# Feature scores of random-feature attention: tiles kept split in on-chip memory, three 32-row products for each head instead of one 72-row product over stacks built through DRAM

## Chip, cores and metric

The kernel runs on all 8 cores of one Trainium2 chip. Each core computes one sequence of 512 tokens, with the same program and no traffic between cores. The metric is device time in microseconds (us) of the slowest core. The time shown for the kernel before is the median of three runs.

## The reference, cut to what matters

One decoder layer: a windowed attention with random features, an mLSTM cross attention over a context, and a gated mixture of eight experts. The change touches only the attention. With 16 heads of width 16 and 24 random features for each head (`M = 24`):

```python
q_prime, q_ls = _sb_features(q, proj, is_query=True)      # exp(x . proj - |x|^2/2 - max) + 1e-4
k_prime, k_ls = _sb_features(k, proj, is_query=False)
...
g_scores  = einsum('bhmd,bhnd->bhmn', q_prime, k_prime) * SCALE + mask   # "feature scores"
global_qk = where(g_scores <= 0, 0.0, g_scores)
l_scores  = einsum('bhmd,bhnd->bhmn', q, k) * SCALE + mask
...
local_score = softmax(l_scores - log_norm) - global_qk * g_prime_scale
out = einsum('bhmn,bhnd->bhmd', local_score, v) + global_out * g_prime_scale
```

The mask keeps a window of 128 earlier positions, so a chunk of 128 queries needs the keys of its own chunk and of the one before it.

## The kernel before, in words

Tokens are cut into four chunks of 128 (`c` = 0 to 3). For each chunk the 16 heads are worked in eight pairs (`u` = 0 to 7). A chunk is a loop of `STEPS = 11` steps `s`, written out by hand on every engine; each engine (TensorE, VectorE, ScalarE, GpSimd) runs its own list in order and waits on semaphores. At step `s` TensorE emits, in this order:

- `scores(c+1, s)`: a mask product over 512 columns (L1477) and two 80-row products of queries and keys (L1482), into bank A.
- `feature_scores(c, s)`: two products of the features (L1493), into bank B. The first two pairs of a chunk are done ahead, at steps 8 and 9 of the chunk before.
- `turn_probs(c, s-2)`: the transposes of the probabilities (L1503), four 128x128 blocks (two for chunk 0), into bank C.
- `probs_times_v(c, s-3)`: the probabilities times the values (L1514), plain float32, into bank D. The output has 32 rows: it lies at partitions `MP*q` to `MP*q+32` with `q = h % HG`, so a head uses one of four column strips of the array.

Between them lie the turns of features (L1459), sums of features (L1468), the turn of the chunk's output (L1524, which waits for a ScalarE copy of bank D, L936), the part of keys beyond the window (L1532, L1542), the output projection (L1556) and, in chunk 3, the gates of the next stage (L1567, L1574). A product of plain float32 operands (L1514, L1542, L1574 and others) appears in the trace as two records; the transposes and the products of split tiles appear as one. VectorE takes the row maxima (`maxima`, L1082), and turns each feature score into a weight (`features_part`, L1107). ScalarE takes the exponentials (L787) and copies the turned probabilities (L923). GpSimd adds the two parts (L720).

Feature scores need float32 accuracy from single-pass products, so each feature tile is split into a high and a low part (ScalarE L777, VectorE L1069), and a score is high x high + low x high + high x low. The kernel before makes this one product by stacking the three terms along the rows: 3 x 24 = 72 rows. Building the stacks needs data to change partitions, and that goes through DRAM: `store_features(c)` on the SyncE queue writes the split tiles (L515, two transfers), and `load_features(c, half)` reads them back in six transfers for each half of the heads (L528). TensorE waits for each half at its first pair. The same queue also carries the stacks of queries and keys (`load_dots`, L508), the context and the expert weights.

After attention come the mLSTM (a long chain on VectorE and ScalarE) and the experts, in which TensorE multiplies without a pause (L1704, L1724: 128-row products of split tiles); the bias of the second layer is a product with 8 rows (L1648).

Of the kernel before, what the change touches and what calls it, by code (L numbers as in the profile page):

```python
# [6 lines left out]
F32 = mybir.dt.float32  # L7
# [6 lines left out]
P = 128  # L14
L = 512
# [218 lines left out]
def decoder_kernel(nc, x, ctx, wqkv, bqkv, proj, wo, bo, igk, igb, fgk, fgb, onw, wg, bg, w1, b1, w2, b2, out):  # L234
    assert 4 * PCOLS == H * 2 * P and 2 * PCOLS == NT * H * MP
    qk_dram = nc.dram_tensor("qk_dram", [NT, 2, 4, P, P], F32, kind="Internal").ap()
    f_dram = nc.dram_tensor("f_dram", [2, 2, 2, NG, P, P], F32, kind="Internal").ap()

    with ExitStack() as stack:
# [13 lines left out]
        qkv_cleared, stacks_cleared = sem("qkv_cleared"), sem("stacks_cleared")  # L253
# [8 lines left out]
        f_stored = sem("f_stored")  # L262
        qs_loaded, fs_loaded = ([sem("%s_loaded%d" % (n, i)) for i in range(2)] for n in ("qs", "fs"))
# [97 lines left out]
        split1 = [sb("split1_%d" % i, [P, 2 * PCOLS], F32R) for i in range(3)]  # L361
        with ExitStack() as early:
            E1 = early.enter_context(nc.sbuf_tensor("E1", [P, H, 2, P], F32))
            GP = early.enter_context(nc.sbuf_tensor("GP", [P, 2, 2, 2, 2, P], F32))
        hidr = sb("hidr", [P, RING, 2, L], F32R)
# [5 lines left out]
        ks, kfs = (split0[0:n, i, :, :].rearrange("p w (h s n) -> p (w h) s n", h=HP, s=2)  # L371
                   for i, n in ((0, QROWS), (1, FROWS)))
        qs, qfs = (split1[i][0:n, :].rearrange("p (h n) -> p h n", h=H) for i, n in ((0, QROWS), (1, FROWS)))
        fhl = split1[2][:, :].rearrange("p (w s g n) -> p w s g n", w=2, s=2, g=NG)
# [8 lines left out]
        xT_n = E0_row[:, 6 * L:8 * L].rearrange("p (k n) -> p k n", k=KC)  # L383
# [12 lines left out]
        def slots(c):  # L396

            return 1 if c == 0 else 2

# [74 lines left out]
        def buffer_free(eng, e, j):  # L474

            if e >= EARLY:
                u = max(i for i, unit in enumerate(UNITS) if unit[0] == e - 2)
                eng.wait_ge(down_full, FIRST_STEP[u] + unit_steps(u))
            elif e == 0 and j < KC:
                wait_full(eng, "s", NT - 1, HP - 1)  # L480
            elif e == 0 or j < KC:
                wait_full(eng, "sg", NT - 1, HP - 1)
            else:
                eng.wait_ge(f_stored, 32 * NT)
                wait_full(eng, "pv", NT - 1)
# [4 lines left out]
        def _(sp):  # L490
# [21 lines left out]
            def store_features(c):  # L512
                wait_evac(sp, "kfT", c)
                for w in range(2):
                    sp.dma_start(f_dram[c % 2, w, :, :, :, :].rearrange("s g p n -> p (s g) n"),  # L515
                                 fhl[:, w, :, :, :].rearrange("p s g n -> p (s g) n").bitcast(F32)).then_inc(f_stored, 16)

            def load_features(c, half):

                if half == 0:  # L520
                    sp.wait_ge(f_stored, 32 * (c + 1))
                if c:
                    wait_full(sp, "sg", c - 1, H // 4 * (half + 1) - 1)
                hs = slice(HP * half, HP * (half + 1))
                gr = slice(NG // 2 * half, NG // 2 * (half + 1))
                for w, dst, srcs in ((0, qfs[:, hs, :], (0, 1, 0)), (1, kfs[:, hs, c % 2, :], (0, 0, 1))):
                    for r, s in enumerate(srcs):
                        sp.dma_start(dst[M * r:M * r + M, :, :].bitcast(F32),  # L528
                                     f_dram[c % 2, w, s, gr, :, :].rearrange("g (h m) n -> m (g h) n", m=MP)[0:M, :, :])\
                          .then_inc(fs_loaded[half], 16)  # L530

# [16 lines left out]
            for t in range(NT):  # L548
                wait_evac(sp, "qkT", t)
                sp.dma_start(qk_dram[t, :, :, :, :].rearrange("s j p n -> p (s j) n"),  # L550
                             qkhl[:, t % 2, :, :, :].rearrange("p s j n -> p (s j) n").bitcast(F32)).then_inc(qk_stored[t], 16)
                if t == 1:
                    sp.wait_ge(stacks_cleared, 4)
                    load_dots(0, 0)
                    load_dots(0, 1)
# [4 lines left out]
            store_features(0)  # L560
            load_features(0, 0)
            load_features(0, 1)
# [30 lines left out]
        def _(pool):  # L593
# [120 lines left out]
            for c in range(NT):  # L714
                for u in range(HP):
# [3 lines left out]
                    e = E2[c % 2][:, 2 * u:2 * u + 2, 0:slots(c), :]  # L719
# [17 lines left out]
        def _(act):  # L737
# [4 lines left out]
            def clear(dst, n):  # L742

                nc.scalar.activation(dst, ident[0:n, :].unsqueeze(1).to_broadcast([n, dst.shape[1], P]), ACT.Copy, scale=0.0)\
                  .then_inc(stacks_cleared, 1)
# [23 lines left out]
            def features_high(c, w):  # L769
# [3 lines left out]
                if w == 0 and c:  # L773
                    act.wait_ge(f_stored, 32 * c)
                if w == 0 and c >= 2:
                    nc.scalar.activation(qf32, src, ACT.Copy)
                nc.scalar.activation(fhl[:, w, 0, :, :], src, ACT.Copy).then_inc(fh_ready, 1)  # L777

            def scores_exp(c, u):
# [4 lines left out]
                for i in range(2):  # L784
                    h = 2 * u + i
# [9 lines left out]
            def copy_ctx(t):  # L795
                wait_full(act, "cxT", t)
# [82 lines left out]
            clear(kfs.rearrange("p h s n -> p (h s) n"), FROWS)  # L879
# [84 lines left out]
        def _(dve):  # L964
# [101 lines left out]
            def features_low(c, w):  # L1066
                name = ("qfT", "kfT")[w]
                dve.wait_ge(fh_ready, 2 * c + w + 1)
                nc.vector.tensor_tensor(fhl[:, w, 1, :, :], bank(name, c)[:, :].rearrange("p (g n) -> p g n", g=NG),  # L1069
                                        fhl[:, w, 0, :, :].bitcast(F32), ALU.subtract).then_inc(evac_of(name, c), 1)  # L1070
# [8 lines left out]
            def maxima(c, u):  # L1079
                wait_full(dve, "s", c, u)  # L1080
                src = bank("s", c, u)[:, :].rearrange("p (h n) -> p h n", h=2)[:, :, 0:slots(c) * P]
                nc.vector.tensor_reduce(nmx[:, 2 * u:2 * u + 2], src, AX.X, ALU.max, negate=True).then_inc(nmx_ready, 1)  # L1082
# [17 lines left out]
            def features_part(c, u):  # L1100
# [3 lines left out]
                for i in range(2):  # L1104
                    h = 2 * u + i
# [292 lines left out]
        def _(pe):  # L1398
# [74 lines left out]
            def scores(c, u):  # L1473
# [6 lines left out]
                for i in range(2):  # L1480
                    h = 2 * u + i
# [5 lines left out]
            def feature_scores(c, u):  # L1487
                if u % (H // 4) == 0:
                    pe.wait_ge(fs_loaded[u // (H // 4)], 96 * (c + 1))
                dst = begin("sg", c, u)  # L1490
                for i in range(2):
                    h = 2 * u + i
                    ins = nc.tensor.matmul(dst[:, i * 256:(i + 1) * 256], qfs[:, h, :],  # L1493
                                           kfs[:, h, :, :].rearrange("p s n -> p (s n)"), start=True, stop=True)
                end(ins, "sg", c, u)

            def turn_probs(c, u):
                pe.wait_ge(p_ready, c * HP + u + 1)
                dst = begin("pT", c, u)
                for i in range(2):  # L1500
                    for k in range(slots(c)):
                        o = (i * slots(c) + k) * P
                        ins = nc.tensor.transpose(dst[:, o:o + P], E2[c % 2][:, 2 * u + i, k, :], ident[:, :])  # L1503
                end(ins, "pT", c, u)

            def probs_times_v(c, u):
                wait_evac(pe, "pT", c, u)
                dst = begin("pv", c) if u == 0 else bank("pv", c)
                for i in range(2):
                    h = 2 * u + i  # L1510
# [351 lines left out]
```

## Time and profile before

| what | value |
|---|---|
| device time, three runs | 420.92 us median (419.91 to 422.25) |
| profiled execution: span of the slowest core (core 3) | 417.3 us |
| its own time beside the span | not recorded; the median of the runs lies 3.6 us above the span |
| spans of the 8 cores | 408.7 to 417.3 us |
| TensorE busy | 352.8 us, 85% of the span |
| VectorE, ScalarE, GpSimd busy | 57%, 49%, 22% |
| feature stores to DRAM | 8 transfers of 512 KB |
| feature loads from DRAM | 48 transfers of 96 KB |

The span runs from a core's first to its last instruction. "PE" is TensorE's multiplications, "PEld" its weight loads, "PEclk" or "clock" the clock that the chip granted TensorE, as a share of 2.4 GHz: 1.00 is 2.4 GHz and 0.50 is 1.2 GHz. Attention, with which this text deals, lies between about 57 and 166 us on core 3.

### The profile page before, as it was taken

What the parts mean: (1) busy time and instruction counts of PE and PEld (TensorE: products, weight loads), DVE (VectorE), ACT (ScalarE), POOL (GpSimd) and SP (SyncE); (2) the same over time, 40 slices, a digit from 0 to 9 for tenths busy, and PEclk for the clock granted to TensorE, in tenths of its full rate; (3) what the DMA queues carried; (4) which work ended last, traced back from release to release, by engine and by line L of the source; (5) the groups of instructions that cost most, each with busy time, mean ns of one, the idle gap of its engine ahead of it and who ended that gap; (6) DMA issues with size and microseconds to landing.
All of it is one profiled execution on the core that took longest, in us unless ns stands there. A gap on an engine that the chain in (4) does not pass through costs nothing.

```text
span 417.3 us, 6114 instructions; the slowest of 8 cores (408.7 to 417.3 us)
## 1 busy us (share of the span) xinstructions
PE 352.8 (85%) x2203; PEld 294.9 (71%) x2203; DVE 236.6 (57%) x499; ACT 204.0 (49%) x445; POOL 91.3 (22%) x117
## 2 busy tenths in 40 slices
PE   0667838769899996885499979999999999999995
PEld 0246627457577574572499979999989888989984
DVE  2778865636636668259745654465374556455322
ACT  1431646627336443431365354677465656656432
POOL 2643452224334345345351100000000000000000
PEclk9989687968959998756689999999999999999999
DMA  6416679764453531022111000153233331500001
GB/s 166 106 55 161 171 160 140 175 99 130 113 150 92 148 124 55 0 77 76 50 50 52 3 0 2 52 151 110 93 103 101 90 113 52 151 2 0 2 1 52
DMA packets 48430, 35.75 MB, mean 86 GB/s; under 512 B 7560, under 2 KB 45968, under 8 KB 48400
## 3 DMA queue, kind: packets, MB, share of 16 engines
q1 hardware_dynamic: 48128, 34.57, 31.9%
q10 hardware_dynamic: 272, 0.79, 0.6%
q8 instruction: 18, 0.29, 0.3%
q14 instruction: 12, 0.10, 0.1%
HBM read 28.53 MB, written 6.82 MB: 85 GB/s over the span
## 4 chain that ended last, share of the span: by engine, by line
PE 66%; DVE 14%; DMA 9%; SPq 3%; issue 3%; ACT 3%; POOL 1%; POOLq 0%; ACTq 0%; DVEq 0%
PE bankA L1704 9%; PE bankB L1724 7%; PE bankC L1724 6%; PE bankC L1704 6%; PE bankB L1704 6%; PE bankE L1724 4%; PE bankD L1724 4%; DMA f_dram<-split 4%; DMA split<-f_dram 3%; PE bankD L1514 2%; PE bankC L1503 2%; DMA xh<-in_x 2%; PE bankB L1493 2%; PE bankD L1614 2%; SPq L528 2%
## 5 line engine op out<-in xcount | busy, mean ns | idle before, releaser
L1387 DVE TENSOR_TENSOR hidr<-kf,hidr 128x512 fp32r<-128x512 f32 x64 | 44.3, 691 | 88.3 <-ACT kf L953 88.0
L720 POOL TENSOR_TENSOR E<-E,GP 128x512 f32<-128x512 f32 (+1 forms) x32 | 37.1, 1161 | 70.3 <-DVE GP L1107 70.1
L1704 PE MATMUL bankA<-qkhl,split 128*128 128x512 f32 (+1 forms) x192 | 44.0, 367 | 0.0
L951 ACT ACTIVATE hidr<-bankA,b1p 128x512 fp32r<-128x512 f32 (+1 forms) x32 | 20.3, 635 | 37.3 <-PE bankA L1704 37.3
L923 ACT ACTIVATE GP<-bankC 128x512 f32<-128x512 f32 (+1 forms) x32 | 17.4, 544 | 39.6 <-PE bankC L1503 39.4
L1704 PEld LDWEIGHTS bankA<-qkhl,split 128*128 128x128 f32 x192 | 31.3, 189 | 4.9 <-issue 0.3
L1724 PE MATMUL bankB<-split,hidr 128*128 128x256 f32 x240 | 33.9, 282 | 0.7 <-DVE hidr L1387 0.7
L1724 PEld LDWEIGHTS bankB<-split,hidr 128*128 128x128 f32 x240 | 32.0, 189 | 3.4 <-DVE hidr L1387 1.4
L1724 PE MATMUL bankC<-split,hidr 128*128 128x256 f32 x240 | 33.9, 282 | 0.0
L1107 DVE SCALAR_TENSOR_TENSOR GP<-bankB,aa,win 128x256 f32<-128x256 f32 (+1 forms) x64 | 25.5, 442 | 9.9 <-PE bankB L1493 9.9
L1724 PEld LDWEIGHTS bankC<-split,hidr 128*128 128x128 f32 x240 | 31.0, 191 | 0.1
L1704 PE MATMUL bankB<-qkhl,split 128*128 128x256 f32 (+1 forms) x144 | 29.8, 352 | 1.1 <-DVE qkhl L1237 1.1
L1704 PE MATMUL bankC<-qkhl,split 128*128 128x256 f32 (+1 forms) x144 | 29.2, 346 | 0.0
L951 ACT ACTIVATE hidr<-bankC,b1p 128x256 fp32r<-128x256 f32 (+1 forms) x24 | 14.0, 582 | 27.4 <-PE bankC L1704 27.4
L1493 PE MATMUL bankB<-split,split 72*128 72x256 f32 x64 | 16.3, 342 | 13.0 <-DMA split<-f_dram 11.3
L1704 PEld LDWEIGHTS bankB<-qkhl,split 128*128 128x128 f32 x144 | 22.6, 200 | 4.5 <-issue 2.2
L787 ACT ACTIVATE E<-bankA,nmx 128x256 f32<-128x256 f32 x48 | 22.3, 474 | 7.0 <-DVE nmx L1082 6.8
L1704 PEld LDWEIGHTS bankC<-qkhl,split 128*128 128x128 f32 x144 | 22.2, 195 | 2.6 <-issue 0.3
L1493 PEld LDWEIGHTS bankB<-split,split 72*128 72x128 f32 x64 | 11.9, 228 | 15.3 <-DMA split<-f_dram 11.9
L1082 DVE TENSOR_REDUCE nmx<-bankA 128x2 f32<-128x512 f32 x24 | 16.4, 684 | 10.6 <-PE bankA L1482 10.5
L951 ACT ACTIVATE hidr<-bankB,b1p 128x256 fp32r<-128x256 f32 (+1 forms) x24 | 13.9, 580 | 16.7 <-PE bankB L1704 16.7
L1724 PEld LDWEIGHTS bankD<-split,hidr 128*128 128x128 f32 x144 | 20.1, 189 | 2.6 <-DVE hidr L1387 0.6
(293 smaller groups left out, 741.2 us busy)
## 6 DMA issues: line engine op xcount, KB each, us to landing
wraw<-in_w SPq DMA_DIRECT2D x16, 512.0 KB, 3.5
split<-f_dram SPq DMA_DIRECT2D x48, 96.0 KB
f_dram<-split SPq DMA_DIRECT2D x8, 512.0 KB, 4.9
qk_tm<-in_w SPq DMA_DIRECT2D x8, 512.0 KB, 3.4
wqkv_sb<-in_w SPq DMA_DIRECT2D x8, 512.0 KB, 4.3
split<-qk_dram SPq DMA_DIRECT2D x48, 64.0 KB, 3.3
qk_dram<-qkhl SPq DMA_DIRECT2D x4, 512.0 KB, 3.6
wqkv_sb<-in_wqkv ACTq DMA_DIRECT2D x1, 768.0 KB, 8.0
```

What stands on the lines that cost most here:

```text
L528: sp.dma_start(dst[M * r:M * r + M, :, :].bitcast(F32), f_dram[c % 2, w, s, gr, :, :].rearrange("g (h m) n -> m (g h) n", m=MP)[0:M, :, :])\
L720: nc.gpsimd.tensor_tensor(e, e, GW[:, u % 2, :, 0:slots(c), :], ALU.add).then_inc(p_ready, 1)
L787: ins = nc.scalar.activation(E2[c % 2][:, h, 0:slots(c), :], src[:, 0:slots(c), :], ACT.Exp, bias=nmx[:, h:h + 1], accum_out=sume[:, h:h + 1])
L923: nc.scalar.activation(PT[:, s % 2, :, 0:a, :], src, ACT.Copy).then_inc(evac_of("pT", c, s - 2), 1)
L951: nc.scalar.activation(hidr[:, n % RING, 0, i * w:(i + 1) * w], bank("up", n)[:, i * w:(i + 1) * w], ACT.Relu, bias=b1p[:, e, k:k + 1])
L1082: nc.vector.tensor_reduce(nmx[:, 2 * u:2 * u + 2], src, AX.X, ALU.max, negate=True).then_inc(nmx_ready, 1)
L1107: ins = nc.vector.scalar_tensor_tensor(GW[:, u % 2, i, 0:slots(c), :], src[:, 0:slots(c), :], aa[:, h:h + 1], win[:, c % 2:c % 2 + slots(c ...
L1387: nc.vector.tensor_tensor(hidr[:, n % RING, 1, :], hid[:, n % RING, :], hidr[:, n % RING, 0, :].bitcast(F32), ALU.subtract).then_inc(hid_s ...
L1493: ins = nc.tensor.matmul(dst[:, i * 256:(i + 1) * 256], qfs[:, h, :], kfs[:, h, :, :].rearrange("p s n -> p (s n)"), start=True, stop=True)
L1503: ins = nc.tensor.transpose(dst[:, o:o + P], E2[c % 2][:, 2 * u + i, k, :], ident[:, :])
L1704: ins = nc.tensor.matmul(dst[:, o:o + chunks * P], w1p[e % 2][w][:, c, k * P:(k + 1) * P], x3[s][:, c, tokens], start=m == 0, stop=m == le ...
L1724: ins = nc.tensor.matmul(dst, hidr[:, n % RING, s, o + t * P:o + (t + 1) * P], w2p[e % 2][w][:, k, :], start=k == 0 and m == 0 and t % 2 = ...
```

## The change

The stacks, the DRAM tensor and the transfers both ways are gone. The split tiles stay where ScalarE and VectorE write them: 128 partitions = 4 heads of a group x 32 (24 features and 8 zeros), for 4 groups. The keys of all four chunks are kept (`kft`, in the slot order 0, 2, 1, 3, so that the two chunks that a product needs can be read in the order of the mask), the queries in two buffers (`qft`). A head's score is three products over its own 32 partitions, which add up in the bank.

A pair of heads must then be such that both share a bank and the same 32 partitions. So the pairs are regrouped: pair `u` held heads `2u` and `2u+1`, and now holds `8*(u//4) + u%4` and that plus 4. All users of a pair follow (`head(u, i)`, `pair(u)`), the product with the values among them. Chunk 0 now multiplies only the 128 columns that it needs, where it multiplied 256. The transposed input `xT_n` gets a buffer of its own, the clearing of the key stack on ScalarE is dropped, and the SyncE queue waits in a few places for what the feature transfers implied before.

```diff
+        kft = split0[:, 1, :, :].rearrange("p s (g c n) -> p s g c n", g=NG, c=NT)
+        qft = split1[1][:, :].rearrange("p (i s g n) -> p i s g n", i=2, s=2, g=NG)
...
+        def head(u, i):
+            return HP * (u // HG) + u % HG + HG * i
+        def pair(u):
+            return slice(head(u, 0), head(u, 1) + 1, HG)
+        def keys_at(c):
+            return (0, 2, 1, 3)[c]
+        def keys_near(c):
+            return slice(keys_at(0), keys_at(0) + 1) if c == 0 else slice(*((0, 3, 2), (1, 3, 1), (1, 4, 2))[c - 1])
...
-            store_features(0)
-            load_features(0, 0)
-            load_features(0, 1)
             load_dots(1, 1)
...
-                store_features(c + 1)
-                load_features(c + 1, 0)
-                if c + 2 < NT:
                     load_dots(c + 2, 1)
-                load_features(c + 1, 1)
                 if c == 1:
+                    wait_full(sp, "v", NT - 1)
+                    wait_full(sp, "qkT", NT - 1)
+                    sp.wait_ge(sq_ready, NT)
...
-            clear(kfs.rearrange("p h s n -> p (h s) n"), FROWS)
...
             def feature_scores(c, u):
-                if u % (H // 4) == 0:
-                    pe.wait_ge(fs_loaded[u // (H // 4)], 96 * (c + 1))
+                if u == 0:
+                    wait_evac(pe, "qfT", c)
+                    wait_evac(pe, "kfT", c)
                 dst = begin("sg", c, u)
+                rows_ = slice(MP * (u % HG), MP * (u % HG) + MP)
                 for i in range(2):
-                    h = 2 * u + i
-                    ins = nc.tensor.matmul(dst[:, i * 256:(i + 1) * 256], qfs[:, h, :],
-                                           kfs[:, h, :, :].rearrange("p s n -> p (s n)"), start=True, stop=True)
+                    g = 2 * (u // HG) + i
+                    for n, (sq_, sk) in enumerate(((0, 0), (1, 0), (0, 1))):
+                        ins = nc.tensor.matmul(dst[:, i * 256:i * 256 + slots(c) * P], qft[rows_, c % 2, sq_, g, :],
+                                               kft[rows_, sk, g, keys_near(c), :], start=n == 0, stop=n == 2)
                 end(ins, "sg", c, u)
...
             def probs_times_v(c, u):
                 wait_evac(pe, "pT", c, u)
                 dst = begin("pv", c) if u == 0 else bank("pv", c)
                 for i in range(2):
-                    h = 2 * u + i
+                    h = head(u, i)
                     q = h % HG
```

## Rows read from the trace of the kernel before

**Rows 1.** Spans and granted clock of two of the cores.
```profile
core 3: 417.3 us, clock 0.906
core 5: 415.6 us, clock 0.909
```

**Rows 2.** Waits of TensorE, core 3, 57 to 128 us: total, times, longest.
```profile
PE bankB L1493 <- DMA split<-f_dram: 11.3, 3, 5.6
PE bankD L1524 <- ACT OTq L936: 1.6, 2, 0.8
...
PE bankA L1477 <- DMA split<-qk_dram: 0.3, 1, 0.3
```

**Rows 3.** Chain of waits, core 3, the second feature trip: start, duration, what.
```profile
73.64 5.85 DMA f_dram<-split
...
81.84 3.92 DMA split<-f_dram
85.80 0.80 PE bankB L1493 x2
```

**Rows 4.** Windows of core 3: length, busy time of each engine, PEclk, DMA share, GB/s.
```profile
57.20:62.80 5.60, 0.04 (x1) 0.00 (x0) 2.51 (x6) 1.02 (x4) 1.08 (x1) 0.62 0.70 150
62.80:68.60 5.80, 5.77 (x25) 5.58 (x26) 3.03 (x8) 3.52 (x13) 2.06 (x3) 0.50 1.12 130
68.60:81.90 13.30, 11.45 (x75) 7.46 (x73) 8.49 (x21) 9.56 (x35) 3.75 (x6) 0.99 0.86 167
...
85.80:95.90 10.10, 9.31 (x40) 7.52 (x41) 4.25 (x9) 4.81 (x17) 3.80 (x3) 0.50 0.42 68
...
113.20:126.70 13.50, 12.69 (x62) 10.92 (x63) 5.10 (x11) 4.57 (x16) 3.80 (x3) 0.50 0.48 127
```

**Rows 5.** Windows of core 5, chunk by chunk, from each chunk's first feature score.
```profile
64.60:87.70 23.10, 17.08 (x99) 12.90 (x99) 12.94 (x34) 13.14 (x46) 5.82 (x8) 0.87 0.99 155
87.70:115.30 27.60, 24.11 (x151) 18.05 (x151) 16.74 (x39) 14.51 (x46) 10.99 (x10) 0.82 0.52 113
115.30:139.40 24.10, 22.68 (x176) 17.08 (x176) 15.54 (x34) 14.58 (x46) 10.95 (x10) 1.00 0.61 151
139.40:162.80 23.40, 19.17 (x152) 14.10 (x150) 18.13 (x40) 9.54 (x18) 9.69 (x8) 0.92 0.33 103
```

**Rows 6.** Chain of waits, core 3, a step of chunk 2 and one of chunk 3.
```profile
134.91 0.24 PE bankA L1482 x2
135.14 0.24 PE bankB L1493 x2
135.39 0.44 PE bankC L1503 x4
135.83 0.57 PE bankD L1514 x8
...
142.94 0.43 PE bankB L1493 x2
```

**Rows 7.** Chain of waits, core 3: other products, of 64 and of 256 columns.
```profile
150.84 0.84 PE bankE L1542 x8
...
152.66 0.86 PE bankA L1574 x4
```

**Rows 8.** Chain of waits, core 3, experts: an 8-row product among 128-row ones.
```profile
266.40 1.42 PE bankC L1724 x12
267.81 0.62 PE bankD L1648 x2
268.44 1.58 PE bankB L1704 x12
...
271.44 1.38 PE bankC L1704 x12
```

**Rows 9.** Timeline of VectorE, core 3: start, duration, instruction, idle before and releaser.
```profile
82.77 0.69 DVE L1082 TENSOR_REDUCE nmx<-bankA 128x2 f32<-128x512 f32 x1
86.64 0.87 DVE L1107 SCALAR_TENSOR_TENSOR GP<-bankB,aa,win 128x256 f32<-128x256 f32 x2 [3.18 <-PE bankB L1493]
```

More of the change, by code:

```diff
@@ L261, in decoder_kernel @@
         qk_stored = [sem("qk_stored%d" % i) for i in range(NT)]
-        f_stored = sem("f_stored")
-        qs_loaded, fs_loaded = ([sem("%s_loaded%d" % (n, i)) for i in range(2)] for n in ("qs", "fs"))
+        qs_loaded = [sem("qs_loaded%d" % i) for i in range(2)]
         qf_exp, qf_ready, kf_sub, kf_exp, kf_ready = sem("qf_exp"), sem("qf_ready"), sem("kf_sub"), sem("kf_exp"), sem("kf_ready")
@@ L360, in decoder_kernel @@
         split0 = sb("split0", [P, 2, 2, 2 * PCOLS], F32R)
-        split1 = [sb("split1_%d" % i, [P, 2 * PCOLS], F32R) for i in range(3)]
+        split1 = [sb("split1_%d" % i, [P, 2 * PCOLS], F32R) for i in range(2)]
         with ExitStack() as early:
+            xT_n = early.enter_context(nc.sbuf_tensor("xT_n", [P, KC, L], F32))
+            pad_n = early.enter_context(nc.sbuf_tensor("pad_n", [P, KC, L], F32))
             E1 = early.enter_context(nc.sbuf_tensor("E1", [P, H, 2, P], F32))
             GP = early.enter_context(nc.sbuf_tensor("GP", [P, 2, 2, 2, 2, P], F32))
+        split1.append(sb("split1_2", [P, 2 * PCOLS], F32R))
         hidr = sb("hidr", [P, RING, 2, L], F32R)
@@ L510, in load_dots @@
                           .then_inc(qs_loaded[half], 16)
[L512 to L530, printed above, removed]
             sp.dma_start(xh[:, :, :], x[0, :, :].rearrange("(t p) d -> p t d", p=P)).then_inc(ln1_loaded, 16)
@@ L718, in _ @@
                     wait_evac(pool, "sg", c, u)
-                    e = E2[c % 2][:, 2 * u:2 * u + 2, 0:slots(c), :]
+                    e = E2[c % 2][:, pair(u), 0:slots(c), :]
                     nc.gpsimd.tensor_tensor(e, e, GW[:, u % 2, :, 0:slots(c), :], ALU.add).then_inc(p_ready, 1)
@@ L1068, in features_low @@
                 dve.wait_ge(fh_ready, 2 * c + w + 1)
-                nc.vector.tensor_tensor(fhl[:, w, 1, :, :], bank(name, c)[:, :].rearrange("p (g n) -> p g n", g=NG),
-                                        fhl[:, w, 0, :, :].bitcast(F32), ALU.subtract).then_inc(evac_of(name, c), 1)
+                high, low = ((kft[:, i, :, keys_at(c), :] if w else qft[:, c % 2, i, :, :]) for i in range(2))
+                nc.vector.tensor_tensor(low, bank(name, c)[:, :].rearrange("p (g n) -> p g n", g=NG),
+                                        high.bitcast(F32), ALU.subtract).then_inc(evac_of(name, c), 1)
             def denominator(c):
@@ L1081, in maxima @@
                 src = bank("s", c, u)[:, :].rearrange("p (h n) -> p h n", h=2)[:, :, 0:slots(c) * P]
-                nc.vector.tensor_reduce(nmx[:, 2 * u:2 * u + 2], src, AX.X, ALU.max, negate=True).then_inc(nmx_ready, 1)
+                nc.vector.tensor_reduce(nmx[:, pair(u)], src, AX.X, ALU.max, negate=True).then_inc(nmx_ready, 1)
             def scale_exponents(c):
@@ L1104, in features_part @@
                 for i in range(2):
-                    h = 2 * u + i
+                    h = head(u, i)
                     src = bank("sg", c, u)[:, i * 2 * P:(i + 1) * 2 * P].rearrange("p (s n) -> p s n", s=2)
@@ L1480, in scores @@
                 for i in range(2):
-                    h = 2 * u + i
+                    h = head(u, i)
                     ins = nc.tensor.matmul(dst[:, i * 256:(i + 1) * 256], qs[:, h, :],
@@ L1502, in turn_probs @@
                         o = (i * slots(c) + k) * P
-                        ins = nc.tensor.transpose(dst[:, o:o + P], E2[c % 2][:, 2 * u + i, k, :], ident[:, :])
+                        ins = nc.tensor.transpose(dst[:, o:o + P], E2[c % 2][:, head(u, i), k, :], ident[:, :])
                 end(ins, "pT", c, u)
@@ L1509, in probs_times_v @@
                 for i in range(2):
-                    h = 2 * u + i
+                    h = head(u, i)
                     q = h % HG
```

24 lines of the change are left out of this document (10 added, 14 removed).

## The prediction, made before the changed kernel was run

> **What bounds the kernel now.** I read the spans of the cores first, then TensorE's waits, the chain of waits, and last windows cut at the clock's edges. The spans [rows 1] show that the cores end within a few microseconds of each other, so what the slowest one gains is not what the program gains: core 3 sets the end, but core 5 is only 1.7 us behind.
>
> TensorE's waits [rows 2] hold one large entry in attention: three waits for the stacks, 11.3 us together. The chain [rows 3] shows such a trip: a store of 5.85 us, a load of 3.92 us, and issue time on the queue between them. TensorE stands still until 85.80 us. The windows [rows 4] show what follows. After each stop the granted clock is 0.50 (1.2 GHz): for 5.8 us after the first, 10.1 us after the second and 13.5 us after the third. TensorE is busy there for 5.77, 9.31 and 12.69 us, so half of that time, 2.9, 4.65 and 6.3 us, is what the lower clock costs. Core 5 has no low stretch after its third stop: its chunk 2 has clock 1.00 [rows 5]. So for core 5 there is less to win than for core 3.
>
> Between the stops TensorE is the bound. In chunk 2 of core 5 it is busy 22.68 of 24.10 us, while VectorE has 15.54 and ScalarE 14.58 [rows 5]. The chain of a step [rows 6] goes from one TensorE group to the next with nothing in between. What is added to TensorE there lengthens the time by as much; what is taken from the queue there gives nothing.
>
> **What it removes.** The trips go. Nothing takes the place of the last two waits: VectorE has its maxima done at 82.77 + 0.69 = 83.5 us and is then idle 3.18 us for the same score [rows 9]. By the code the feature tiles are split five steps before they are used. At the first stop TensorE can go on from 57.2 us, but it soon needs a ScalarE copy that follows two exponentials; I estimate 1.6 us of waiting there from ScalarE's 1.02 us of exponentials in that window [rows 4] and a copy behind them. The clock is then not lowered, I assume, since TensorE no longer stops for long. The freed queue only starts other transfers sooner; TensorE waits for one of them, the query stacks, for 0.3 us in all [rows 2]. The dropped clear of ScalarE lies in the prologue, in which TensorE waits for VectorE; I cost it, the new `xT_n` buffer and the new waits of the queue (for work long done) at nothing. If that cover were gone they would still be under 1 us.
>
> **What it adds: the products.** A pair had 2 products of 256 columns in 0.24 us, 0.12 each [rows 6], and gets 6. The experts' products of the same width, each with a weight load of its own and adding up in a bank, take 1.42 / 12 = 0.118 us [rows 8]. Six take 0.71 us: +0.47. In chunk 0 they have 128 columns. Below, the price is bounded by half of that (0.06 each), above by 0.118. Products of only 64 columns with 128 weight columns take 0.84 / 8 = 0.105 [rows 7], so the weight load sets the pace; I take 0.107: 0.64 us, +0.40.
>
> **The shape of the array.** No 32-row product of full width stands among these steps; the nearest are 8-row ones in the experts [rows 8]. Two records of 256 columns take 0.62 us there, where 256 columns of plain float32 take 0.86 / 4 = 0.215 us each [rows 7]: 0.19 us too much. The group behind them takes 1.58 us instead of 1.38: 0.20 more. So going to a narrow-row shape and back costs 0.39 us. The same is seen on leaving the 32-column products: two feature products take 0.43 behind them, 0.24 otherwise [rows 6]. The feature scores now lie between the 80-row products and the transposes: +0.39 us for a step of chunks 0 to 2. In chunk 3 most of them follow a strip-shaped product already, so I take +0.2. Bounds: 0 (if 32 rows are treated as 72 are) and 0.39; I take the upper one for chunks 0 to 2, since 8 rows are nearer to 32 than 72 are.
>
> **The lost pairing.** This is not written in the changed function. Each record of the value products (L1514) streams 128 columns of float32, which costs 0.44 / 4 = 0.11 us in the transposes [rows 6] and half of 0.215 in the gates, whose products are all in one strip of the array [rows 7]. Eight should take 0.86 us; they take 0.57, with some 0.1 for the change of shape in it [rows 6]. So two run at a time, which I read as the two heads of the pair: `2u` and `2u+1` lie in neighbouring column strips. The new pair has `h` and `h + 4`, the same strip, and must run one after the other: eight then take 0.86 + 0.1 us. I add 8 x 0.107 - 4 x 0.107 = 0.43 us a step, and 0.21 in chunk 0 with half the records. Bounds: 0 and 0.43.
>
> **The sum, on core 5**, with chunk 0 and the clock's part from the like windows of core 3.
> - Chunk 0, from 57.2 us to the next chunk's first feature score (28.6 us now). TensorE is busy 5.77 + 11.45 us; at the full clock that is 14.3. Added: 8 x 0.79 + 6 x 0.21 = 7.6. With 1.6 of waiting: 23.5 us. Change: -5.1.
> - Chunk 1 (27.6 us): the low stretch gives back 4.65, the third stop 1.8, small waits that the longer work covers 0.5. Added: 8 x 0.86 + 2 x 0.21 + 6 x 0.43 = 9.9. Change: +3.0.
> - Chunk 2 (24.1 us, no stop, full clock): 8 x 0.86 + 8 x 0.43 = 10.3, less 0.6 of waits covered. Change: +9.7.
> - Chunk 3 (23.4 us, TensorE busy 19.17): 8 x 0.47 + some 1.3 for shape + 8 x 0.43 = 8.5, and 0.8 for the last value products in the next stage. TensorE is idle for 4.2 us here, most of it behind VectorE's chain of gates at the end; that chain starts only some 3.7 us later (it hangs on a gate product and a feature score of the middle steps), while TensorE arrives there 6.5 us later, so I let all 4.2 be covered. Change: +5.1.
>
> Together -5.1 + 3.0 + 9.7 + 5.1 = +12.7 us. Core 5 then spans 415.6 + 12.7 = 428.3. Core 3, which also gets back its third low stretch (6.3), spans 417.3 + 12.7 - 6.3 = 423.7. So core 5, or a core like it, sets the end. The median of the runs is 3.6 us above the span of the profiled execution (420.9 against 417.3); with that, 428.3 + 3.6 = 432 us, 2.6% slower.
>
> **Rivals.**
> - *The two that run at a time are not the two heads* (but, say, the two records of one head). The regrouping then costs nothing: 24 x 0.43 + 8 x 0.21 = 12.0 us less on paper, 11 with what idle time comes back in chunk 3. 421 us, no change. For it: the rows don't name heads. Against: the gates' products, two records each, run one after another. Chance 0.14.
> - *The shape costs nothing*: neither the change of rows nor the strips have a price for these products. Left are the extra products, 24 x 0.47 + 8 x 0.40 = 14.5 us, while the stops and low stretches still go. 22 us of my 36 fall away, but some 5 of waiting comes back: 12.7 - 22 + 5 = -4 on core 5, 415.6 - 4 + 3.6 = 415 us, faster. This is the other side; it decides once what is added to a step of the later chunks is under about 0.8 us (I have 1.29). Against it stand the 0.19 and 0.20 us of the 8-row products. Chance 0.11.
> - *The clock still falls.* TensorE keeps short waits at each chunk's end (up to 0.8 us for a copy of the output, L1524 [rows 2]), next to a 1.6 us one at the start. For it: the third stop of core 3 was only 1.8 us (11.3 - 5.6 - 3.9) and was followed by 13.5 us at 0.50. Against: the like stop on core 5 was not. Two stretches like that of 10.1 us cost 4.65 each: 441 us. Chance 0.12.
> - *Weight loads show.* All products of a pair use one row strip. If a load can't pass under the product before it in the same strip, five loads of 0.107 us show in each step: 32 x 5 x 0.107 = 17 us, 449 us. Against it: the 1.42 / 12 of the experts, where loads and products share all rows and still take only 0.118 us [rows 8]. The Trainium skill ("TensorE: Matmul & The Clock Gate", Part 3, The mechanism) says that a weight load overlaps products in flight only when its row group is another one; by that this rival would be the forecast, and the 128-row rows here speak against it. Chance 0.05.
> - *As summed*: 0.58, between 425 and 440.
>
> **How the numbers follow.** A measurement of this kernel tells about 0.5% from no change, 2 us. Slower by more: the forecast, the clock, the loads and a little of the first rival, 0.77. Faster by more: the second rival and the lower edge of the first, 0.14. Within: 0.09. The range for 8 in 10 reaches from the first rival to the clock's: 420 to 442.
>
> **What would show it.** No wait of the feature scores on a transfer, and clock 1.00 from about 60 us to the end of chunk 2. Six records for a pair in 0.7 us, with some 0.2 us ahead of and behind them. The eight value records in 0.95 us instead of 0.57, none starting beside another. The third chunk some 34 us long on every core. I am wrong if value records still start in pairs, if the 32-row group costs like a 72-row one, or if the windows after chunk ends still show 0.50.

## The result and the profile after

The changed kernel takes **439.50 us** (median of five runs, 438.91 to 442.79) and the kernel before, on the same chip, 421.99 us (419.91 to 422.25). The ratio is 1.0437, with an interval from 1.0390 to 1.0484: slower by 4.4%. I had forecast 432 us in a range from 420 to 442. The sign and the range held; the median lies 7.5 us above the forecast, and that rest has one main cause, as will be seen. In some executions of any version the cores of one die run at a lower clock and the time is longer; the ratios leave these out.

The spans of the cores in the profiled execution, which took 442.79 us:

```profile
core 0: 441.1 us, clock 0.906
core 1: 427.4 us, clock 0.939
core 2: 427.4 us, clock 0.936
core 3: 434.2 us, clock 0.917
core 4: 427.9 us, clock 0.936
core 5: 432.3 us, clock 0.916
core 6: 426.3 us, clock 0.935
core 7: 435.3 us, clock 0.909
```

These are two groups. Four cores (1, 2, 4 and 6) span 426.3 to 427.9 us; I had worked out 428.3. The other four, at a lower mean clock, span 432.3 to 441.1 and set the end. Before, the cores lay within 408.7 to 417.3. The other four runs of the changed kernel look the same: in each, at least two cores lie above 432 us, and never are they the same set.

Head of the page of the changed kernel (core 0): the span and the transfers.

```profile
span 441.1 us, 6307 instructions; the slowest of 8 cores (426.3 to 441.1 us)
...
DMA packets 30319, 26.85 MB, mean 61 GB/s; under 512 B 6856, under 2 KB 27856, under 8 KB 30288
```

The change did what it says: 26.85 MB are moved, 35.75 before. TensorE's waits on core 3 from 57 to 170 us (waited for: total, times, longest):

```profile
PE bankD L1520 <- ACT OTq L928: 2.3, 3, 0.8
PE bankE L1407 <- ACT cxT L792: 1.9, 1, 1.9
...
```

The 11.3 us of waits for the stacks [rows 2] are gone and no transfer is in the list (what it holds beside these two is under 0.5 us). One wait of 1.9 us is left early in chunk 0, the one for which I had put 1.6; it is called the stop below. Now a step of chunk 2, from the chain of waits on core 3; it answers to [rows 6]:

```profile
136.65 0.99 PE bankD L1510 x8
137.64 0.43 PE bankA L1470
138.07 0.24 PE bankA L1475 x2
138.31 0.90 PE bankB L1489 x6
139.21 0.59 PE bankC L1499 x4
139.80 0.99 PE bankD L1510 x8
```

From one value product to the next are 3.15 us. Read it group by group against before: the feature scores take 0.90 us instead of 0.24, the transposes behind them 0.59 instead of 0.44, the eight value records 0.99 instead of 0.57. That is +1.23 us for a step, where I had 1.29.

The windows of core 4, chunk by chunk as in [rows 5] (length, busy time of each engine, granted clock, DMA share, GB/s):

```profile
58.30:84.00 25.70, 23.78 (x132) 18.17 (x131) 14.56 (x36) 13.96 (x50) 6.89 (x9) 0.87 0.23 60
84.00:117.10 33.10, 32.13 (x184) 24.63 (x183) 17.36 (x42) 14.30 (x46) 10.98 (x10) 0.90 0.15 43
117.10:150.10 33.00, 32.06 (x209) 24.67 (x208) 17.39 (x39) 14.52 (x46) 10.91 (x10) 1.00 0.04 15
150.10:177.00 26.90, 26.12 (x183) 20.26 (x182) 17.23 (x38) 9.43 (x17) 9.26 (x7) 1.00 0.24 79
```

The third chunk takes 33.0 us at full clock on this core and on every other (24.1 before), and TensorE is busy in 97% of it. Now the slowest core, 0, and a part of core 3's chunk 0 by itself:

```profile
59.40:93.40 34.00, 32.27 (x132) 23.73 (x131) 14.69 (x36) 14.05 (x50) 6.92 (x9) 0.60 0.17 45
93.40:131.00 37.60, 36.63 (x183) 27.64 (x182) 17.58 (x42) 14.39 (x46) 10.96 (x10) 0.77 0.11 31
```

```profile
62.00:86.00 24.00, 24.00 (x88) 17.56 (x87) 7.83 (x18) 9.72 (x35) 3.62 (x5) 0.51 0.06 17
```

The same 132 records of chunk 0 take 25.7 us on core 4 and 34.0 on core 0. On core 3 TensorE is busy for all 24.00 us from 62 to 86, without a gap, at a clock of 0.51. Before, the clock came back within 5.8 to 13.5 us of a stop [rows 4]. Here it stays at 1.2 GHz for 24 to 27 us on cores 0, 3, 5 and 7, and 7 us on the other four. In chunks 2 and 3 it is 1.00 on all eight cores, with the same 32-row products.

Where the fall lies against the stop tells the two groups apart. On cores 1, 2, 4 and 6 it lies inside the stop. On core 3 it comes 0.5 us after its end, and on cores 0, 5 and 7 0.5 to 1.4 us before it begins, in work without a gap. Core 7 (timeline of TensorE): the second group of feature products already takes 1.42 us instead of 0.88, and the stop comes behind it.

```profile
57.46 0.88 PE L1489 MATMUL bankB<-split,split 32*128 32x128 f32 x6
59.11 1.42 PE L1489 MATMUL bankB<-split,split 32*128 32x128 f32 x6
61.91 0.69 PE L1407 MATMUL bankE<-ident,sqt 128*128 128x128 f32 x2 [1.38 <-ACT cxT L792]
```

So on these three cores the stop can't be what lowered the clock. The question for the experiments: what keeps the clock down while TensorE hardly stops? And a second one: are the three prices of a step (products, shape, lost pairing) what I took them for?

### The profile page after: what moved, and what is told of

The parts are those of the page before. It is cut to its first block, busy times and chain, and to the rows that moved or that the text cites. A ratio compares the mean times of both kernels' runs of the same rounds, so it can differ in the third digit from the quotient of the medians.

```text
span 441.1 us, 6307 instructions; the slowest of 8 cores (426.3 to 441.1 us)
## 1 busy us (share of the span) xinstructions
PE 390.3 (88%) x2331; PEld 324.0 (73%) x2331; DVE 238.3 (54%) x499; ACT 199.7 (45%) x444; POOL 91.3 (21%) x117
## 2 busy tenths in 40 slices
DMA packets 30319, 26.85 MB, mean 61 GB/s; under 512 B 6856, under 2 KB 27856, under 8 KB 30288
## 4 chain that ended last, share of the span: by engine, by line
PE 78%; DVE 12%; SPq 2%; issue 2%; ACT 2%; DMA 1%; POOL 1%; POOLq 0%; ACTq 0%; DVEq 0%
PE bankA L1700 9%; PE bankB L1489 7%; PE bankD L1510 7%; PE bankB L1720 6%; PE bankC L1720 6%; PE bankC L1700 6%; PE bankB L1700 5%; PE bankC L1499 4%; PE bankE L1720 4%; PE bankD L1720 4%; PE bankE L1461 2%; PE bankA L1470 2%; PE bankA L1475 2%; PE bankD L1610 1%; DMA bo_bc<-in_bo 1%
## 5 line engine op out<-in xcount | busy, mean ns | idle before, releaser
L1380 DVE TENSOR_TENSOR hidr<-kf,hidr 128x512 fp32r<-128x512 f32 x64 | 44.2, 691 | 88.4 <-ACT kf L945 88.2
L1489 PE MATMUL bankB<-split,split 32*128 32x256 f32 (+1 forms) x192 | 35.9, 327 | 0.0
L1510 PE MATMUL bankD<-GP,v_tm 128*32 128x128 f32 x224 | 33.9, 297 | 0.0
L1489 PEld LDWEIGHTS bankB<-split,split 32*128 32x128 f32 x192 | 29.3, 219 | 6.0 <-issue 3.9
L1100 DVE SCALAR_TENSOR_TENSOR GP<-bankB,aa,win 128x256 f32<-128x256 f32 (+1 forms) x64 | 25.7, 444 | 12.1 <-PE bankB L1489 12.1
L1510 PEld LDWEIGHTS bankD<-GP,v_tm 128*32 128x32 f32 x224 | 23.5, 117 | 6.9 <-issue 5.7
L1700 PEld LDWEIGHTS bankB<-qkhl,split 128*128 128x128 f32 x144 | 22.6, 200 | 4.5 <-issue 2.2
```

Source lines behind the costliest of these rows:

```text
L1100: ins = nc.vector.scalar_tensor_tensor(GW[:, u % 2, i, 0:slots(c), :], src[:, 0:slots(c), :], aa[:, h:h + 1], win[:, c % 2:c % 2 + slots(c ...
L1380: nc.vector.tensor_tensor(hidr[:, n % RING, 1, :], hid[:, n % RING, :], hidr[:, n % RING, 0, :].bitcast(F32), ALU.subtract).then_inc(hid_s ...
L1489: ins = nc.tensor.matmul(dst[:, i * 256:i * 256 + slots(c) * P], qft[rows_, c % 2, sq_, g, :], kft[rows_, sk, g, keys_near(c), :], start=n ...
L1510: ins = nc.tensor.matmul(dst[MP * q:MP * q + MP, (h // HG) * P:(h // HG + 1) * P], v_tm[:, chunk, h, :], PT[:, u % 2, i, k, :], start=k == ...
L1700: ins = nc.tensor.matmul(dst[:, o:o + chunks * P], w1p[e % 2][w][:, c, k * P:(k + 1) * P], x3[s][:, c, tokens], start=m == 0, stop=m == le ...
```

## The experiments

Each run is compared with the kernel before on the same chip; that kernel took 421.3 to 422.0 us beside each group of runs, so times are also compared across groups. "Chunk 2" and the like are the stretches from one chunk's first feature score to the next's, read from the trace of the profiled execution. Two theories of the long stretch: **the stop** of 1.9 us lowers the clock, and by chance it comes back late; or **the narrow products**, of 32 rows, keep it down.

**1. The trips alone.** Features in place, but one product of 72 rows for a head, of the high tile, and the old pairs. It leaves out the low parts of the scores and multiplies the rows of several heads.

```diff
-                    for n, (sq_, sk) in enumerate(((0, 0), (1, 0), (0, 1))):
-                        ins = nc.tensor.matmul(dst[...], qft[rows_, c % 2, sq_, g, :], kft[rows_, sk, g, ...], start=n == 0, stop=n == 2)
+                    ins = nc.tensor.matmul(dst[...], qft[0:FROWS, c % 2, 0, g, :], kft[0:FROWS, ...], start=True, stop=True)
...
-            return HP * (u // HG) + u % HG + HG * i
+            return 2 * u + i
```

> The trips through DRAM go and nothing is added: the tiles stay in place, but a head's score is one 72-row product of 256 columns, as before, and the pairs are 2u and 2u+1, as before. Left out: the low parts, and the right rows (the product reads rows 0 to 71 of the group's high tile), so the values of the feature scores are others. My theory (what the trips and the clock behind them are worth): chunk 0 shrinks from 28.6 to some 19 us and chunk 1 from 27.4 to some 21, 16 us less on the slowest core, 404 to 408 us. Rival (little is won, the work behind the trips was bound by something else): above 415 us.

Measured: 403.82 us (402.73 to 405.85), ratio 0.9598 (0.9526 to 0.9669). Chunks 0 to 2 on core 4:

```profile
56.40:77.30 20.90, 15.99 (x101) 11.94 (x100) 13.84 (x35) 13.92 (x50) 7.04 (x9) 0.92 0.26 68
77.30:99.90 22.60, 19.94 (x152) 14.72 (x151) 16.47 (x41) 14.39 (x46) 10.99 (x10) 1.00 0.18 51
99.90:123.90 24.00, 22.56 (x177) 16.99 (x175) 16.85 (x39) 14.52 (x46) 10.92 (x10) 1.00 0.10 37
```

The trips and the low stretches behind them cost the kernel before 17 us. With them gone and little added the clock is 1.00 in chunks 1 and 2. In chunk 0 the stop is longer than in the changed kernel, 3.2 us on every core, and yet the low stretch lasts only 3 to 7 us. So the change gives up 439.5 - 403.8 = 36 us on TensorE to win 17.

**2. The regrouping alone**, in the kernel before: `head(u, i)` and `pair(u)` for all users of a pair; stacks and trips stay (and `xT_n` lies in another idle buffer).

```diff
             def probs_times_v(c, u):
...
-                    h = 2 * u + i
+                    h = head(u, i)
                     q = h % HG
```

> The kernel before with its stacks and trips, and only the pairs regrouped to h and h+4. My theory (two value products ran at a time because the heads of a pair lay in two column strips): eight value records take 0.95 us instead of 0.57, 12 us more work on TensorE of which up to 4 is covered: 430 to 434 us. Rival (the two that ran at a time were the two records of one head): 422 us, and the records still take 0.57.

Measured: 422.63 us, ratio 1.0052 (1.0013 to 1.0092). A step of chunk 2 from the chain of core 1:

```profile
128.66 0.24 PE bankB L1500 x2
128.91 0.44 PE bankC L1510 x4
129.35 0.99 PE bankD L1521 x8
```

Eight value records take 0.99 us and not 0.57, with nothing else of the step changed: the two that ran at a time were the two heads of the pair. Chunk 2 takes 27.0 us on every core instead of 24.1. Yet the total hardly moved, and I had expected 430 to 434 us. TensorE's waits on core 1 tell a part of why:

```profile
PE bankB L1500 <- DMA split<-f_dram: 8.8, 2, 5.0
```

Two waits are left of three. The longer steps give the second half of chunk 2's features time to arrive, and with the third wait goes the third low stretch, which cost cores 3, 6 and 7 of the kernel before 5.5 us in chunk 2 (29.6 against 24.1). These were the three longest. The other five did get longer in the profiled execution, by 1.7 to 4.7 us (core 0 from 410.5 to 414.7), but they had not set the end. A part of the work that is added ahead of a late transfer was thus covered by the trips. In the changed kernel nothing covers it.

**3. Strips apart.** In the changed kernel the second head of a pair gets its output in the strip two further, so that the heads of a pair are in different column strips again; VectorE reads the output in three pieces for it.

```diff
-                    q = h % HG
+                    q = (h % HG + 2 * i) % HG
```

> The changed kernel, but the value products of the second head of a pair go to a column strip two further on, so that a pair has two strips again; VectorE reads the output back in three pieces instead of one. My theory: the eight value records take 0.57 us again, 10 to 12 us less than the changed kernel: 428 us. Rival (pairing is not the cause): 440 us.

Measured: 438.72 us (438.18 to 440.40), ratio 1.0427 (1.0354 to 1.0501). Core 5, chunks 0 to 2:

```profile
55.90:90.50 34.60, 32.70 (x131) 22.93 (x130) 15.29 (x39) 13.85 (x50) 6.90 (x9) 0.57 0.17 44
90.50:123.30 32.80, 32.01 (x184) 23.73 (x183) 16.65 (x40) 14.39 (x46) 10.97 (x10) 0.78 0.12 32
123.30:152.90 29.60, 28.64 (x209) 21.23 (x208) 17.46 (x41) 14.48 (x46) 10.96 (x10) 1.00 0.07 29
```

Chunk 2 falls from 33.0 to 29.6 us where its clock is 1.00 (six cores), 8 x 0.42, exactly the pairing; cores 0 and 1 have a low stretch of 10.2 us in it and take 34 us. The time doesn't fall, because the low stretches grow: on cores 1, 2, 5 and 6 the clock is 0.50 without a break for 44 to 48 us, from about 60 to 106 us, with TensorE busy nearly throughout (44.2 us of it on core 5). The slowest core, 4 (437.2 us), has two, of 31 and 20 us. On cores 0 and 3, where it was 7 us, the spans are 418.0 and 419.7 us. What the steps win, the clock takes on the core that decides. The fall lies inside the stop on cores 0, 3 and 7, which get 7 us (core 7 a second stretch of 17 us from 72.5 us), and outside it on the five with 31 to 48 us: the same division as in the changed kernel. The four other runs, with cores from 419.5 to 438.6 us and clocks from 0.882 to 0.934 (here 0.883 to 0.930), give the same time.

**4. Products of 128 rows.** Only the rows that a product reads are changed, not their number: each multiplies the four heads of its group together instead of one.

```diff
-                rows_ = slice(MP * (u % HG), MP * (u % HG) + MP)
+                rows_ = slice(0, P)
```

> The changed kernel, but each of the six feature products takes all 128 rows instead of 32, so that the array keeps its shape. The sums then run over four heads, so the values are others; count, columns and weight loads are the same. My theory (going to 32 rows and back costs 0.39 us a step): the group takes 0.71 us instead of 0.90 and 0.2 more goes around it, 9 to 11 us less: 429 us. Rival (the shape costs nothing, the products alone are dear): 439 us. Open: whether the long stretch at half clock in chunk 0, on half of the cores, stays: if it comes from narrow products, it goes and the slowest core gains some 8 us more (421 us).

Measured: 421.76 us, ratio 1.000 (0.996 to 1.004): 17.7 us less than the changed kernel, with the same number of instructions. A part of a step of chunk 2 (chain, core 4), then chunks 1 and 2 (windows, core 4):

```profile
123.80 0.71 PE bankB L1489 x6
124.51 0.44 PE bankC L1499 x4
124.95 0.99 PE bankD L1510 x8
```

```profile
81.30:109.80 28.50, 26.65 (x184) 21.50 (x183) 17.21 (x42) 14.39 (x46) 11.00 (x10) 1.00 0.12 31
109.80:140.40 30.60, 29.65 (x209) 24.15 (x207) 17.37 (x40) 14.56 (x46) 10.95 (x10) 1.00 0.11 35
```

Six products without a change of shape take 0.71 us, 0.118 each, which was the price taken from the experts [rows 8]. With 32 rows they take 0.90, and the transposes behind them 0.59 instead of 0.44: the shape costs 0.19 going in and 0.15 coming out, and over chunk 2 33.0 - 30.6 = 2.4 us, 0.30 a step. Taken chunk by chunk on core 4, less half of the low time that goes (1.7 us in chunk 0, 3.4 in chunk 1), the shape is worth 1.3 + 1.2 + 2.4 + 0.3, some 5 us of the 17.7; this is an estimate. The rest, some 12 us, is the clock: the low stretch in chunk 0 lasts 3 to 7 us on all eight cores, though the stop ahead of it is still there (2.4 us long here), and chunk 1 has none at all (28.5 us against 33.1). Chunk 0 takes 22.7 to 24.2 us instead of 25.7 to 34.0. So what keeps the clock down in chunks 0 and 1 goes with the 32-row products and not with the length of the stop.

**5. The stop filled.** Nine products of 512 columns, whose result nobody reads, ahead of the wait in chunk 0.

```diff
                         turn("cxT", ...)
+                        if s == 1:
+                            for _ in range(9):
+                                nc.tensor.matmul(banks["D"][:, :], qkhl[:, 0, 0, 0, :], qkhl[:, 0, 0, :, :]..., start=True, stop=True)
```

> The changed kernel, with nine more products of 512 columns in chunk 0 at step 1, into a bank that is free there, where TensorE waits 1.9 us for a copy of the context. Their result is not used. Theory A (the long stretch at 1.2 GHz on half of the cores starts because TensorE stops there): no stretch begins near 61 us on any core, chunk 0 takes 23 to 24 us everywhere, the slowest core spans 427 to 429: 430 to 432 us. Theory B (the narrow feature products hold the clock down, whatever went ahead): the stretches stay on about half of the cores, 438 to 441 us.

Measured: 434.23 us, ratio 1.0286 (1.0176 to 1.0395). Chunk 0 on core 4, then on core 0:

```profile
56.40:79.60 23.20, 23.04 (x141) 17.38 (x140) 14.38 (x36) 14.06 (x50) 6.94 (x9) 1.00 0.25 66
```

```profile
56.80:86.00 29.20, 29.04 (x141) 21.03 (x139) 14.36 (x36) 14.30 (x50) 7.03 (x9) 0.77 0.21 53
```

Both theories hold half. Without the stop cores 1, 4, 6 and 7 keep the full clock through chunk 0, and only core 3 still has a fall near 61 us, of 3 us. So the stop has a part in the falls that lay inside it. On cores 0, 2 and 5 the clock falls all the same, from 66 or 68 to 80 or 82 us, in work without any gap over 0.2 us. Core 0:

```profile
57.00:68.10 11.10, 10.94 (x71) 9.10 (x71) 7.16 (x18) 6.89 (x24) 3.92 (x5) 1.00 0.38 93
68.10:81.80 13.70, 13.70 (x47) 9.06 (x46) 4.41 (x10) 5.62 (x20) 2.18 (x3) 0.50 0.03 8
```

There it falls without a stop. That the narrow products lower it is the reading that runs 4 and 6 support, whose 128-row chunks show no such fall; no run has 128 rows and the stop filled.

**6. 128 rows in chunk 0 only**; chunks 1 to 3 as in the changed kernel.

```diff
+                rows_ = slice(MP * (u % HG), MP * (u % HG) + MP) if c else slice(0, P)
```

> The changed kernel, but in chunk 0 alone the six feature products take all 128 rows (sums over four heads, so other values there); chunks 1 to 3 have 32 rows. Theory B (narrow products of chunk 0 keep the clock at 1.2 GHz once it has fallen): chunk 0 takes 23 to 24 us on all cores, low for under 7 us, chunks 2 and 3 still take 33.0 and 27.0 us: 429 to 431 us. Theory A (only the stop counts, the shape of the products doesn't): half of the cores still take 33 us for chunk 0, 437 us or more.

Measured: 427.69 us, ratio 1.0173 (1.0082 to 1.0264). Chunk 0 takes 22.8 to 24.2 us on every core; no long stretch is left. Chunk 1, with 32 rows, has a low stretch of 3 to 10 us on every core again (31.7 to 34.7 us), where run 4 had none. The 32 rows of chunk 0 are thus worth about 439.5 - 427.7 = 12 us of the time (7 to 15 by the interval of its ratio), of which some 1 us is the shape (run 4). The effect goes with the rows, chunk by chunk.

**7. Two pairs interleaved.** The products of pairs `u` and `u+1` alternate: they use neighbouring row strips and write different banks.

```diff
+                        for w in range(2):
+                            rows_ = slice(MP * ((u + w) % HG), MP * ((u + w) % HG) + MP)
+                            last[w] = nc.tensor.matmul(dsts[w][...], qft[rows_, c % 2, sq_, g, :], kft[rows_, sk, g, ...], start=n == 0, stop=n == 2)
```

> The changed kernel, but TensorE does the feature products of two pairs at a time, every second step, taking one product of pair u and one of pair u+1 in turn; they lie in different row strips and write different banks. Theory (products in different row strips run side by side, and the shape is changed half as often): twelve products take some 0.75 us instead of 1.42, chunk 2 falls from 33.0 to 29 us, 428 to 431 us if the clock behaves as before, less if it recovers. Rival (they run one after another): twelve take 1.4 us, chunk 2 takes 32 us.

Measured: 419.91 us, ratio 1.0008 (0.9972 to 1.0043). From the chain of core 3:

```profile
122.85 0.24 PE bankA L1476 x2
123.10 0.91 PE bankB L1492 x12
124.00 0.59 PE bankC L1503 x4
124.59 0.99 PE bankD L1514 x8
...
126.18 0.24 PE bankA L1476 x2
126.42 0.44 PE bankC L1503 x4
```

Twelve products take 0.91 us, where six took 0.90: products in different strips run side by side. And every second step has no feature scores, so the shape is changed half as often (transposes 0.44 again). Chunk 2 takes 29.4 us. The low stretch in chunk 0 is 7 to 10 us on all cores, and chunk 1 has none on seven of eight. The Trainium skill ("TensorEngine Tiling (Array Packing)", Key Properties) states both: different tiles work in parallel, and a change of the tiling mode drains TensorE. The trace agrees, as far as times can show it: 12 products in the time of 6, and 0.34 us for a change in and out (run 4).

**8, 9, 10. Interleaved and strips apart together**, the same with the stop filled, and the first of these again in more rounds. Their edits are those of runs 3, 7 and 5.

> The two together: feature products of two pairs in turn, and the value products of a pair in two column strips. Theory: chunk 2 takes 26 us, chunk 0 some 21: the sum of both gains, 413 to 417 us, under the kernel before, if the clock does not stay low. If it stays low through chunks 0 and 1, as it did with the strips apart alone, 425 us or more.

> Feature products of two pairs in turn, value strips apart, and the nine unused products in the wait of chunk 0. If the stop at 59 to 61 us is what starts the one stretch at 1.2 GHz that is left in chunk 0, chunk 0 falls from 22.7 to 20 or 21 us on most cores: 411 to 413 us. If other gaps of chunk 0 start it as well, nothing changes: 414 us.

> The same kernel as the one with both (two pairs in turn, strips apart), with more rounds and beside the one with the wait filled: 413 to 416 us, 1 to 2% under the kernel before, and chunk 2 in 26.2 us on every core.

| kernel | median (lowest, highest) us | ratio (interval) |
|---|---|---|
| 8, both | 414.38 (413.49, 415.56) | 0.9882 (0.9815, 0.9949) |
| 9, both, stop filled | 414.18 (411.82, 415.80) | 0.9837 (0.9791, 0.9882) |
| 10, both again | 412.80 (411.46, 429.57) | 0.9805 (0.9760, 0.9850) |

A part of a step and chunk 2 of run 8 (chain, core 3; window, core 4):

```profile
121.24 0.91 PE bankB L1497 x12
122.14 0.59 PE bankC L1508 x4
122.73 0.57 PE bankD L1519 x8
```

```profile
107.60:133.90 26.30, 24.87 (x210) 18.32 (x209) 17.30 (x41) 14.51 (x46) 10.85 (x10) 1.00 0.13 43
```

Both pairings are there, in the scores and in the values, and chunk 2 takes 26.3 us. This version is faster than the kernel before, by 1.2 and 2.0% in its two measurements (both intervals lie below 1), and 5 to 6% faster than the changed one. Filling the stop adds nothing: six cores win up to 1.7 us in chunk 0 (21.0 to 22.6 instead of 22.7), but two have a low stretch of 14 and 10 us in the midst of it and take 26.1 and 24.5, and the slowest core decides.

## Why the prediction missed by 7.5 us, by its steps

- **What bounds the kernel**: right. TensorE is the bound between the stops, and what was added to it lengthened the chunks by as much.
- **The removal**: right. No wait on a transfer is left, a wait of 1.9 us where I put 1.6, and run 1 shows what the trips were worth, 17 us.
- **"The clock is then not lowered, I assume, since TensorE no longer stops for long."** This is the step that failed. On each core the clock falls in chunk 0 and again in chunk 1 (7 us at 0.50 in 33.1, 10 and 17 us on cores 1 and 0), and on half the cores it stays down through most of chunk 0. My clock rival had two stretches of 10.1 us after short stops, 441 us. Four cores (1, 2, 4 and 6) show just that, only shorter: 7 us at the stop, and 7 us (10 on core 1) in chunk 1, 0.7 to 1.0 us behind the 0.78 us wait for the copy of chunk 0's output (core 4: wait to 88.75 us, fall at 89.5). They span 426 to 428 us. That the time came near 441 is luck: it is set by the long stretches, which the rival did not have. What runs 4 and 6 show is that the stretches shorten or go when the feature products of a chunk take 128 rows, and run 5 that the clock can fall without a stop. In the rows that I read of before each low stretch stood behind a stop; I took a stop for the only cause, and its length for the measure.
- **The products**: 0.47 us forecast, 0.71 - 0.24 = 0.47 measured (run 4).
- **The shape**: 0.39 a step forecast from 8-row products, 0.19 + 0.15 = 0.34 in the chain and 0.30 over a chunk. The bound of 0 was wrong, the upper one a little high.
- **The lost pairing**: 0.43 forecast, 0.99 - 0.57 = 0.42 measured, and run 2 shows that it comes from the regrouping and from nothing else.
- **The sum by chunks**: chunk 2 33.0 us against 33.8, chunk 3 27.0 against 28.5. Chunk 0, forecast at 23.5, is 25.7 to 25.9 on four cores and 33.4 to 34.0 on the others; chunk 1, forecast at 30.6, is 33.1 on six cores, 34.6 and 37.6 on two. A stretch of 7 us at half clock costs 3.4, so chunk 1 would be 29.7 without it. (The shape stands in chunk 3 as some 1.3 us, where eight steps at 0.2 would be 1.6; it changes nothing here.)
- **A gain that the sum left out**: the kernel before has a low stretch at the end of chunk 3 too, on all eight cores. The last window of [rows 5] shows it as 0.92, and I read only the 1.00 of chunk 2. On core 5 it begins at 159.0 us, between two stops of 1.7 and 1.8 us (waits for VectorE and GpSimd), and lasts 10.2 us:

```profile
159.00:162.80 3.80, 2.05 (x13) 1.29 (x12) 3.12 (x8) 0.60 (x1) 2.99 (x3) 0.50 0.41 138
```

In the changed kernel these stops are covered and chunk 3 has clock 1.00. That is 1.0 us of the 1.5 by which chunk 3 came out shorter, and more behind it.
- **Which core sets the end.** On cores with short stretches the errors cancel: 426.3 to 427.9 us, forecast 428.3. Core 4 against core 5 of before: -3.7 us up to chunk 1's first feature score (forecast -5.1), +5.5 in chunk 1 (+3.0), +8.9 in chunk 2 (+9.7), +1.6 from there to the end (+5.1), together +12.3 against +12.7. Low stretches that I had not put in are made up by those of before that I had not taken out. So the near hit of 428.3 is in part luck. The end is set by a core with a long stretch. Which core that is changes from run to run, and in all five runs at least two had one by their spans. The 3.6 us that I added for the median became 1.7 (442.79 - 441.1) in the profiled execution.
- **The rivals.** "Two at a time are not the heads" falls with run 2, "the shape costs nothing" with run 4. "Weight loads show" falls too: six products in one row strip, each with its load, take 0.90 us with the change of shape in it, so at most 0.15 each and, less the 0.19 of shape, 0.118. The 0.107 us that each load would have added is not there. "The clock still falls" is what happened, in part and otherwise.

My two large misses in the experiments are of the same kind (runs 1, 6 and 10 came out 0.2 to 1.3 us under what I had expected). In run 2 work was added and the time stayed; in run 3 work was taken away and the time stayed. Both times the step changed as expected, and something else on the cores that set the end (a late transfer, the clock) took the difference.

**Open.** Why a fall inside the stop is followed by 7 us and one beside it by 24 us or more, as on all 16 cores of the changed kernel and run 3, isn't settled; the cores differ by no instruction, and the set changes from run to run. Nor is it settled why the same 32-row products run at full clock in chunks 2 and 3; those of chunk 0 have 128 columns and the others 256, and no run varies that. The runs with 128 rows also have a longer stop (2.4 us for 1.9), but in run 1 it is 3.2 us and in run 5 there is none, so its length alone doesn't order them. That pairing raises work per time in run 7 and that its long stretches are gone is one observation; run 3, which also packs its value products more closely, has the longest of all, so closer packing by itself is not the cure. No run separates the row strips from the number of rows.

## What to carry to other kernels

Narrow products are no cheaper than full ones, and they have two prices of their own: the change of shape, and a clock that stayed at half for tens of microseconds in gapless work, in two of the four chunks here. Before a 72-row product is cut into 32-row ones, see that products of different strips and banks stand next to each other, and that a regrouping doesn't put two outputs which ran side by side into one strip. On several cores, look at the spread of the spans: a saving that hangs on the clock is worth what it is on the worst core.

## What the runs showed of the hardware that I had not expected

- TensorE was held at 1.2 GHz for 24 to 27 us, and in run 3 for 44 us, while it was busy nearly without a gap (core 3: 24.00 of 24.00 us); with 128-row products in the same places the clock was back in 3 to 7 us.
- The clock also fell within gapless work (run 5, cores 0, 2 and 5, 29.04 of 29.20 us busy on core 0; changed kernel, cores 0, 5 and 7).
- A fall inside the stop was followed by 7 us at 1.2 GHz, one just before or behind it by 24 us or more (16 cores in two executions with 32-row products, one pair at a time).
- Two streams of 32-row products in different row strips and banks ran side by side at no price: 12 in 0.91 us.
- A transfer's lateness can be a cushion: 2.9 us added to a chunk of the kernel before cost 0.5% of the time, some 2 us, where three more chunks had been lengthened too.
